# A layer with attention and a top-1 mixture of experts on one core: the first batch's picks by GpSimd, no clock fillers behind them, turning and modulating by halves, and the routed rows cleared in quarters

## The diff under test

GpSimd makes the four picks of the first batch between the second and third of its four powers of the second norm; VectorE made them before. TensorE multiplies them at once behind the output projection, and no longer between the second batch's logits and its counting. All the clock fillers behind the projection go. The second batch's transposes and its modulation are done by halves of two tiles each, with two more banks; the projection's last transposes by halves too. VectorE's gate work is split in two, and its order changes. The 1 MB write that clears the routed rows in DRAM is cut in four, one behind each of four scalings of attention rows. Expert 1's rows are read back ahead of expert 0's.

```diff
-        H2_BANKS = ((0, 1), (0, 7))
+        H2_BANKS = ((0, 1), (0, 1), (0, 7), (2, 3))
 ...                                             # SyncE
-            for e in range(E):
+            for e in [1, 0] + list(range(2, E)):
                 sp.dma_start(routed[:, e, :], routed_dram[e * CAP:(e + 1) * CAP, :]).then_inc(routed_in[e], 16)
 ...                                             # GpSimd
-            pool.dma_start(routed_dram.rearrange("(p e) d -> p e d", p=P),
-                           zeros_row[:].unsqueeze(1).to_broadcast([P, E, D + TAGS])).then_inc(routed_zero, 16)
             for pair in range(1, SENT):
                 scale_out(pair)
+                if pair < SENT - 1:
+                    quarter = slice((pair - 1) * E // 4, pair * E // 4)
+                    pool.dma_start(routed_dram.rearrange("(p e) d -> p e d", p=P)[:, quarter],
+                                   zeros_row[:].unsqueeze(1).to_broadcast([P, E // 4, D + TAGS])).then_inc(routed_zero, 16)
 ...
+            power(0)
+            power(1)
+            pool.wait_ge(masks_done, 3)
+            pool.wait_ge(place_taken, 1)
+            for t in range(TB):
+                nc.gpsimd.tensor_scalar(picks[:, t], slot_no[:], g_one[:, 4, t:t + 1], None,
+                                        ALU.is_equal).then_inc(picks_by_pool, 1)
+                pool.wait_ge(picks_by_pool, t + 1)
+            power(2)
+            power(3)
+            pool.wait_ge(routed_zero, 64)
 ...                                             # ScalarE
-            act.wait_ge(aT_done, 1)
-            nc.scalar.copy(attnT[3], bank[0][:]).then_inc(aT_by_act, 1)
+            for half in range(2):
+                act.wait_ge(aT_done, half + 1)
+                nc.scalar.copy(attnT[3][:, half * D:(half + 1) * D], bank[2 * half][:, 0:D]).then_inc(aT_by_act, 1)
+            act.wait_ge(cols_saved, 1)
+
+            def modulate_half(half, c):
+                act.wait_ge(h2T_done, DC * (half + 1) + c + 1)
+                nc.scalar.activation(h2T[:, 1, c, half * D:(half + 1) * D], bank[H2_BANKS[2 + half][c]][:, 0:D],
+                                     ACT.Identity, bias=h2_cols[:, 0, 1, c:c + 1],
+                                     scale=h2_cols[:, 1, 1, c:c + 1]).then_inc(h2T_by_act, 1)
+
+            modulate_half(0, 0)
+            modulate_half(0, 1)
+            modulate_half(1, 0)
             act.wait_ge(h2_norm, NT)
             for t in (TB + 2, TB + 3):
                 last = nc.scalar.copy(xres[:, t, :], bank[X1_BANK[t]][:, 0:D])
             last.then_inc(x1_by_act, 1)
-            act.wait_ge(cols_saved, 1)
-            act.wait_ge(h2T_done, DC + 1)
-            nc.scalar.activation(h2T[:, 1, 0, :], bank[H2_BANKS[1][0]][:], ACT.Identity, bias=h2_cols[:, 0, 1, 0:1],
-                                 scale=h2_cols[:, 1, 1, 0:1]).then_inc(h2T_by_act, 1)
 ...                                             # VectorE; weigh is now sum_gates (up to the maximum) and tag_gates
-            weigh(0)
             number_tokens(0)
-            bound_tokens(0)
+            sum_gates(0)
+            tag_gates(0)
 ...
             normalise_pair(2)
+            bound_tokens(0)
             normalise_pair(3)
-            modulate_columns(1, 1)
+            dve.wait_ge(h2T_done, DC * B + DC)
+            nc.vector.tensor_scalar(h2T[:, 1, 1, D:2 * D], bank[H2_BANKS[3][1]][:, 0:D], h2_cols[:, 1, 1, 1:2],
+                                    h2_cols[:, 0, 1, 1:2], ALU.mult, ALU.add).then_inc(h2T_by_dve, 1)
+            choose(1)
+            sum_gates(1)
+            number_tokens(1)
             dve.wait_ge(masks_done, 3)
-            pick(0, TB)
-            choose(1)
-            weigh(1)
-            number_tokens(1)
             pick(TB, TB + 1)
+            pick(TB + 1, TB + 2)
+            tag_gates(1)
             bound_tokens(1)
-            for t in range(TB + 1, NT):
-                pick(t, t + 1)
+            pick(TB + 2, TB + 3)
+            pick(TB + 3, TB + 4)
 ...                                             # TensorE
-            keep_clock(2, to=0)
-            pe.wait_ge(var2_done, NT // 2)
-            keep_clock(2, to=0)
+            pe.wait_ge(h2_done, 1)
+            pe.wait_ge(x1_done, 3)
+            pick_first(0)
+            pe.wait_ge(gate_sub, 1)
+            pe.wait_ge(place_taken, 1)
             transpose_h2(1)
-            pe.wait_ge(gate_sub, 1)
-            keep_clock(1, to=2)
-            pe.wait_ge(h2T_by_act, 1)
+            pe.wait_ge(h2T_by_act, 3)
             pe.wait_ge(h2T_by_dve, DC + 1)
             logits(1)
             turn_logits(1)
             pe.wait_ge(x1_by_act, 1)
             turn_h2_back(1)
-            pe.wait_ge(h2_done, 1)
-            pe.wait_ge(h2_norm, NT)
-            pick_first(0)
-            pe.wait_ge(gate_sub, 2)
-            pe.wait_ge(slots_done, 1)
             count(1)
-            keep_clock(2, to=0)
             pe.wait_ge(h2_back, 2)
             pick_first(1).then_inc(first_done, 1)
```

More of the change, by code:

```diff
@@ L282, in adaln_attention_moe_kernel @@
             sem, ("wo_scaled", "cols_in", "cols_done", "cols_saved"))
-        picks_by_dve, first_by_dve, first_by_act = map(
-            sem, ("picks_by_dve", "first_by_dve", "first_by_act"))
+        picks_by_pool, picks_by_dve, first_by_dve, first_by_act = map(
+            sem, ("picks_by_pool", "picks_by_dve", "first_by_dve", "first_by_act"))
         expert_marked, x1_by_act = map(sem, ("expert_marked", "x1_by_act"))
@@ L617, in _, with power @@
             pool.wait_ge(tags_done, 1)
-            pool.dma_start(routed_dram.rearrange("(p e) d -> p e d", p=P),
-                           zeros_row[:].unsqueeze(1).to_broadcast([P, E, D + TAGS])).then_inc(routed_zero, 16)
             for pair in range(1, SENT):
                 scale_out(pair)
-            for k in range(NT // 2):
+                if pair < SENT - 1:
+                    quarter = slice((pair - 1) * E // 4, pair * E // 4)
+                    pool.dma_start(routed_dram.rearrange("(p e) d -> p e d", p=P)[:, quarter],
+                                   zeros_row[:].unsqueeze(1).to_broadcast([P, E // 4, D + TAGS])).then_inc(routed_zero, 16)
+            def power(k):
                 ts = slice(2 * k, 2 * k + 2)
@@ L630, in _ @@
                 pool.wait_ge(rstd2_done, k + 1)
-            pool.wait_ge(routed_zero, 16)
+            power(0)
[9 more added lines that the diff above has]
+            pool.wait_ge(routed_zero, 64)
             def scatter(b):
@@ L1004, in choose, with sum_gates @@
                 link(nc.vector.tensor_scalar(number, best, -float(CAP), float(E * CAP), ALU.mult, ALU.add))
-            def weigh(b):
-                _, _, exps, top, total, _, _, _, _, gate = of_batch(b)
+            def sum_gates(b):
+                _, _, exps, top, total, _, _, _, _, _ = of_batch(b)
                 dve.wait_ge(gate_exp, b + 1)
@@ L1010, in weigh, with tag_gates @@
                 nc.vector.tensor_reduce(top, exps, AX_X, ALU.max).then_inc(exps_taken, 1)
+            def tag_gates(b):
+                _, _, _, top, total, _, _, _, _, _ = of_batch(b)
                 dve.wait_ge(exps_taken, 2 * b + 2)
@@ L1077, in modulate_columns @@
                 dve.wait_ge(h2T_done, DC * b + c + 1)
-                nc.vector.tensor_scalar(h2T[:, b, c, :], bank[H2_BANKS[b][c]][:], h2_cols[:, 1, b, c:c + 1],
+                nc.vector.tensor_scalar(h2T[:, b, c, :], bank[H2_BANKS[0][c]][:], h2_cols[:, 1, b, c:c + 1],
                                         h2_cols[:, 0, b, c:c + 1], ALU.mult, ALU.add).then_inc(h2T_by_dve, 1)
@@ L1336, in transpose_o @@
                 return last
[L1338 to L1341, removed]
             def wo_product(k, to):
@@ L1362, in transpose_h2 @@
             def transpose_h2(b):
+                halves = 1 + b
                 for t in range(TB):
+                    half = t * halves // TB
                     pe.wait_ge(h2_norm, TB * b + t + 1)
                     for c in range(DC):
-                        last = nc.tensor.transpose(bank[H2_BANKS[b][c]][:, t * P:(t + 1) * P],
+                        at = t * P - half * D
+                        last = nc.tensor.transpose(bank[H2_BANKS[2 * b + half][c]][:, at:at + P],
                                                    h2[:, TB * b + t, c * P:(c + 1) * P], ident[:])
-                        if t == TB - 1:
+                        if (t + 1) % (TB // halves) == 0:
                             last.then_inc(h2T_done, 1)
@@ L1503, in _ @@
             pe.wait_ge(slot_taken, slot_no_of["out", NG // 2 - 1] + 1)
-            transpose_attn(3, 0)
+            for half in range(2):
+                for q in range(2 * half, 2 * half + 2):
+                    last = nc.tensor.transpose(bank[2 * half][:, q % 2 * P:(q % 2 + 1) * P], attn[:, 3, q, :], ident[:])
+                last.then_inc(aT_done, 1)
             wo_tile(TB + 3, 0)
             pe.wait_ge(xg_done, NT)
-            pe.wait_ge(aT_by_act, 1)
```

(20 more changed lines are left out.)

## The computation

```python
sa, ca, ga, sb, cb, gb = modulation(c)
h = layernorm(x) * (1 + ca) + sa
x = x + ga * attention(h)              # 32 query heads, 8 key heads of width 8, rotary positions
h = layernorm(x) * (1 + cb) + sb
logits = h @ w_gate                    # 8 experts, top 1, 128 places each
expert, gate = argmax(logits), max(softmax(logits))
place = how many earlier tokens chose the same expert; at 128 or over the token is dropped
y = gate * (gelu(h[expert's rows] @ w1[expert]) @ w2[expert])
return x + gb * y
```

## Baseline

| what | value |
|---|---|
| median of 3 runs | 305.97 us |
| profiled execution, its time and its span | 306.42 us, 304.7 us |
| TensorE busy | 288.2 us (95%) |
| VectorE busy | 213.8 us (70%) |
| ScalarE busy | 167.6 us (55%) |
| GpSimd busy | 105.2 us (35%) |
| mean granted TensorE clock | 0.992 of full speed |
| chain that ended last, by engine | TensorE 79%, DMA 6%, VectorE 5% |
| one GpSimd multiply by a scalar or addition of one, 128x512 | 1.51 us |

### Its profile

The page is one execution under the profiler, slowest core; times in us unless marked ns, Lnnn a source line. Parts: engine busy times, 40 slices in busy tenths (PEclk is TensorE's granted clock), DMA queues, the critical chain, the costliest instruction groups (busy, mean ns, idle before and its releaser), DMA issues.

```text
span 304.7 us, 4732 instructions
## 1 busy us (share of the span) xinstructions
PE 288.2 (95%) x1703; PEld 150.5 (49%) x1703; DVE 213.8 (70%) x340; ACT 167.6 (55%) x330; POOL 105.2 (35%) x120
## 2 busy tenths in 40 slices
PE   7999999999999999899999999999999989999990
PEld 3543323334333343233333333343466889999980
DVE  7678879997989999889899999716876033222321
ACT  1134347888788887787787788777415111112100
POOL 6229700658267999301001001003034522223331
PEclk9999999999999999999999999999999999999996
DMA  6933630257985847757427624429106195001100
GB/s 203 321 74 101 203 95 24 71 129 258 322 248 165 253 128 236 207 157 241 161 95 209 196 66 147 158 55 347 34 2 210 54 277 194 27 31 37 34 29 29
DMA packets 29184, 44.39 MB, mean 146 GB/s; under 512 B 5541, under 2 KB 19141, under 8 KB 29034
## 3 DMA queue, kind: packets, MB, share of 16 engines
q1 hardware_dynamic: 26602, 36.10, 38.1%
q0 software_dynamic: 2560, 8.01, 8.5%
HBM read 31.52 MB, written 11.94 MB: 143 GB/s over the span
## 4 chain that ended last, share of the span: by engine, by line
PE 79%; DMA 6%; DVE 5%; issue 3%; ACT 3%; POOL 2%; SPq 0%; POOLq 0%; DVEq 0%; ACTq 0%
PE bank L1300 18%; PE bank L1328 18%; PE max_pair L1287 10%; PE bank L1587 8%; PE max_pair L1572 8%; DMA sb_qx<-sb_shift_rows 4%; PE max_pair L1155 4%; PE bank L1186 2%; DVE sb_negmax L903 2%; ACT sb_probs L769 2%; PE max_pair L1349 1%; PE bank L1209 1%; PE bank L1306 1%; DMA routed_scratch<-sb_experts,sb_slot_i 1%; PE bank L1356 1%
## 5 line engine op out<-in xcount | busy, mean ns | idle before, releaser
L903 DVE TENSOR_REDUCE sb_negmax<-max_pair 128x2 f32<-128x1024 f32 x128 | 151.2, 1220 | 16.3 <-PE max_pair L1287 15.7
L769 ACT ACTIVATE sb_probs<-bank 128x512 f32<-128x512 f32 x250 | 130.5, 603 | 26.4 <-PE bank L1300 26.3
L1300 PE MATMUL bank<-sb_qx,sb_kx 64*128 64x512 f32 x250 | 87.2, 465 | 2.5 <-DMA sb_qx<-sb_shift_rows 1.6
L1328 PE MATMUL bank<-sb_probs,sb_vx 128*18 128x512 f32 x512 | 67.4, 598 | 0.6 <-ACT sb_probs L769 0.3
L1300 PEld LDWEIGHTS bank<-sb_qx,sb_kx 64*128 64x128 f32 x250 | 36.2, 184 | 64.2 <-ACT sb_probs L769 55.3
L1287 PE MATMUL max_pair<-sb_kx,sb_qx 62*128 62x512 f32 x256 | 57.7, 432 | 0.6 <-DVE sb_negmax L903 0.4
L586 POOL TENSOR_TENSOR sb_experts<-sb_attn 64x512 f32<-64x512 f32 x6 | 7.7, 1287 | 77.5 <-DMA sb_attn<-rec_scratch 77.4
L1287 PEld LDWEIGHTS max_pair<-sb_kx,sb_qx 62*128 62x128 f32 x256 | 25.7, 185 | 17.0 <-issue 7.8
L811 ACT ACTIVATE sb_late<-max_pair 128x512 f32<-128x512 f32 x16 | 9.6, 597 | 43.5 <-PE max_pair L1572 43.5
L1572 PE MATMUL max_pair<-sb_attn,sb_experts 128*128 128x128 f32 x256 | 29.8, 275 | 0.6 <-DVE sb_attn L1109 0.6
L1572 PEld LDWEIGHTS max_pair<-sb_attn,sb_experts 128*128 128x128 f32 x256 | 29.5, 192 | 1.0 <-issue 0.8
(11 more groups left out here) (194 smaller groups left out, 247.8 us busy)
## 6 DMA issues: line engine op xcount, KB each, us to landing
sb_experts<-w_in SPq DMA_DIRECT2D x16, 1024.0 KB, 5.8
sb_qx<-qx_scratch SPq DMA_DIRECT2D x30, 128.0 KB, 3.6
qx_scratch<-sb_experts POOLq DMA_DIRECT2D x2, 1024.0 KB, 5.0
sb_kx<-kx_scratch SPq DMA_DIRECT2D x30, 64.0 KB, 3.8
qx_scratch<-sb_experts POOLq DMA_DIRECT2D x3, 512.0 KB, 4.5
o_scratch<-sb_o_sbuf SPq DMA_DIRECT2D x6, 256.0 KB, 2.1
routed_scratch<-sb_experts POOLq DMA_DIRECT2D x1, 1040.0 KB, 7.3
sb_probs<-routed_scratch SPq DMA_DIRECT2D x8, 130.0 KB, 2.6
```

The lines of the kernel that those rows point to most:

```text
L769: nc.scalar.activation(probs[:, j % 2, i, :], tile_bank[n][:], ACT.Exp, scale=SCALE).then_inc(tile_taken, 1)
L903: nc.vector.tensor_reduce(negmax[:, g % 2, :, i, j], max_pair[n % 2][:], AX_X, ALU.max, negate=True).then_inc(slot_taken, 1)
L1300: nc.tensor.matmul(tile_bank[n][:], kx[rows_h, g % SLOTS, j * P:(j + 1) * P].bitcast(F32R), qx[rows_h, g % SLOTS, i // HALVES, :].bitcast( ...
L1328: last = nc.tensor.matmul(o_bank[32 * i:32 * i + WIDE, :], vx[:, at:at + WIDE], probs[:, j % 2, i, :], start=(j == 0 and g % 2 == 0), stop ...
```

## A guess before measuring

The prediction took TensorE to set the end, bounded by when expert 1's rows reach SBUF. From 305.97 us it took 2.0 us for that chain and 0.8 us for the clearing: 303.1 us, range 301.6 to 304.9.

## Measured

New time over old: 0.9957, so close to no change.

The changed kernel takes 305.33 us (median of 20 runs, 303.81 to 307.82), the kernel before 306.95 us (20 runs). The ratio is 0.9957, with a 95% interval of 0.9937 to 0.9976: 0.0043 x 306.95 = 1.3 us faster, where 2.8 us were forecast. The three runs from which the forecast started had shown 305.97 us for the kernel before, so 1 us of the distance from 303.1 us is only that.

The account below looks back on a forecast made before the run.

Parts of the forecast that it names:

- products taken at full clock after the fillers went: TensorE's first expert products: without fillers they were to end some 2.9 us earlier.
- then wait longer: TensorE after its first expert products: it waits for expert 1's rows, which stay the limit; 2.0 us gained there.
- strongest way to a slower kernel: First expert's products: gaps without fillers halve the clock, some 6 us longer, about 308 us; slower by over 0.5%: 0.07.
- the slots: Second batch's slot numbers: first-batch picks and gates' reciprocal leave the path, a further 0.4 us, 1.5 us in all.
- Turning and modulating by halves: Second batch's transposes and modulation: no fillers, only two tiles' transposes and a 256-wide pass remain, 1.1 us gained.
- GpSimd's four picks: First batch's picks on GpSimd: about 0.5 us each, fitting into its idle gap before 224.87.
- Reading expert 1 first: Read-back of routed rows: expert 1 ahead of expert 0 saves one issue, 0.4 to 0.5 us.
- Scatter and read-back keep their durations: End of the chain to expert 1's rows: scatter stays at 2.87 us, read-back at 2.16 us.
- Clearing in quarters: Clearing write on top of the shift rows, whose late transfer cost TensorE 1.1 us: quarters give 0.8 us back.
- 2.0 us behind the attention: Chain from second-batch norm to expert 1's rows in SBUF: total gain there 2.0 us, the rows staying the limit.

## Looking back

### Why the prediction was wrong: the gain was there, and the granted clock took about half of it

**The main cause.** With the change as it is the kernel is 1.3 us faster (ratio 0.9957), and 12 of 20 executions ran at a mean granted clock of 0.980 to 0.991; the kernel before never showed less than 0.992 in 40 executions. Two variants of the change kept the clock in all of their executions, six each, and both gave about twice the gain. With nine short clock fillers (matmuls whose results nobody reads) in TensorE's gaps the kernel was 0.0083 x 306.68 = 2.5 us faster (0.9917); with the clearing put back into one write, and no fillers, 0.0085 x 306.68 = 2.6 us (0.9915). Taking the fillers alone out of the kernel before made it 3.1 us slower (1.0102), all six executions losing the clock. So the fillers were no idle work: without them the turning starts sooner, and the loss of clock can cost more than that gains.

How long the clock was low does not give the price. Of the changed kernel's own executions the eight that kept it average 304.96 us, four at 0.980 or 0.981, like the profiled one, 304.98 us, six at 0.986 305.87 us and two at 0.991 307.51 us. The twelve that lost it average 305.85 us, but they spread by 1.5 us, and the two fastest of all, 303.81 and 303.85 us, are among them.

**The step that failed: products taken at full clock after the fillers went.** The forecast let TensorE's first expert products end 2.9 us sooner and "then wait longer", at no cost. With one clearing write and the clock kept they ended 3.3 us sooner (24.6 us behind the attention's last products, 27.9 us before), in the profiled execution of the change 1.1 us (26.7 us). The forecast had the loss of the clock as its strongest way to a slower kernel, but gave slower 0.07 and priced it once, at about 308 us. The loss is frequent, and the traces show it in two places with different prices. In the profiled execution TensorE was busy for 2.89 of 4.00 us between the small products of turning and logits; then the clock fell to 1.2 GHz for 6.5 us. That cost 0.5 us at the slots (16.54 us behind the attention's last products, against 16.04 us in the three variants whose traces kept the clock there without fillers) and 1.7 us on the second batch's picks, most of it hidden, since TensorE still came to expert 1's rows just as they landed. In the other place nothing is hidden: with the old read order put back TensorE stood idle for 2.42 us before the rows, the clock fell right behind, and 61.04 us were left to the end instead of 59.08 us. The kernel before stood there for 0.78 us and kept its clock; the change with one clearing write stood there for 1.82 us and kept it too. The profiled execution of the changed kernel shows only the first place, the variants with longer waits only the second. A shorter way to the wait thus made a longer wait, and behind the longest waits the products that set the end ran partly at half the clock.

The Trainium skill, TensorE: Matmul & The Clock Gate, section "HAM oscillation — how this bites in real kernels", describes that coupling: waits for a DMA between short bursts of matmuls throttle TensorE, and the next burst starts at the lower clock. This case's traces agree in part: after waits of 2.02, 2.24 and 2.42 us, 64 products took 8.87, 8.28 and 7.86 us, and 7.31 us without a fall, but the burst still began at full clock after the waits of 2.02 and 2.24 us, where its first two transposes took 0.44 us as before. The Trainium skill, TensorE: Matmul & The Clock Gate, section "Part 1: The HAM clock gate", says that the gate has two states, half and full rate. The traces agree, with 0.50 inside the slow stretches and 1.00 on both sides.

**Turning and modulating by halves, 1.1 us forecast, and the slots, 1.5 us in all.** Right in kind and too small. At full clock the slots stand 18.32 - 16.04 = 2.3 us sooner behind the attention's last products. One part was overlooked, the projection: its last transposes, copied by halves, let its last four products start 0.43 us sooner. GpSimd's four picks took 0.68 us each, not 0.5 us, and still fitted into the gap.

**Reading expert 1 first, 0.4 to 0.5 us.** Right in kind where the read ran as usual: with one clearing write it took 2.00 us from the last scatter's landing to expert 1's transposes with the new order and 2.66 us with the old, one trace each. In the profiled execution of the changed kernel it took 3.21 us, and nothing was saved. What was not forecast is what the order does to the clock: with one clearing write, 0 of 6 executions lost it with the new order and 11 of 12 with the old, and the ratio was 0.9915 against 0.9990. With the clearing in quarters it was 12 of 20 against 11 of 12, and 0.9957 against 0.9968, which does not tell the two orders apart.

**Scatter and read-back keep their durations.** They do not: over the traces of the two kernels and the six variants the last scatter took 2.22 to 3.57 us to land, and the chain's read-back 1.94 to 3.15 us. The four traces without fillers in which the clock was still full at the slots have the four slowest scatters, 3.31 to 3.57 us against 2.22 to 2.87 us in the others, so that part of what the slots gained was lost again; why is not shown. The read-back of 3.15 us is the profiled execution's, for expert 1's rows. Its slow issue, 1.40 us where the median is 0.43 us, is the third of the eight and stands behind expert 1's, so it is not shown to be the reason.

**Clearing in quarters, 0.8 us.** Right in size when made alone: 0.8 us (0.2 to 1.4 us), though the stall it was read from, 1.1 us, is there in two of four traces with one write (1.1 and 0.8 us) and in none of four with quarters. Within the change it does not add up: with the clearing back in one write the kernel was faster (0.9915 against 0.9957), and none of six executions lost the clock.

**The sum.** 2.0 us behind the attention and 0.8 us from the clearing were forecast, 2.8 us. With fillers that kept the clock 2.5 us were measured, with the change as it is 1.3 us; the difference of 1.2 us goes to the clock, with an uncertainty of about 1.0 us (an estimate from the two intervals). The start of the sum, 305.97 us, was itself 1 us low. That the total of 2.5 us comes so near to 2.8 us is in part luck, as the slots gained more than forecast and the scatter gave some of it back.

**What stays open.** What decides between two executions of the same kernel whether the clock falls is not shown, nor where it fell in those executions of the changed kernel that left no trace. Why the change lost the clock in 12 of 20 executions with the clearing in quarters, and in none of six with one write, is open too. Fillers in the wait for expert 1's rows were not tried.

### What to carry to other kernels

A clock filler belongs to the path as a price and as a protection: before taking it out, look at what TensorE would do in its place, and put short ones into the gaps that remain, sized to end before the wait they stand in. When work ahead of a DMA wait is made shorter and the DMA is not, the wait grows, and the products behind it may run at half the clock; shortening the wait, here by reading first what is needed first, made that rarer with one clearing write (0 of 6 executions against 11 of 12). For gains of half a per cent count from a common event inside the traces and look at the granted clock of every execution, not only of the profiled one.

### What the runs showed that I had not expected

Taking out work that leads nowhere made the kernel 3.1 us slower, twice the 1.62 us that its trace shows at the rows. The attention's last products started anywhere from 215.96 to 219.45 us over the eight traces; that spread is larger than the whole effect of the change. Waits for transfers differ between the traces, and the latest of them also had half the clock from 28.5 to 31.5 us. And with one clearing write the order of two reads of 130 KB each was worth 0.0075 of the time, or 2.3 us, although one issue is only 0.43 us.
